# A vision-transformer tower with a top-k feed-forward part: an earlier table store, a search whose arithmetic moves between engines, and a subtraction in four operations

## The diff under test

- The store of a table chunk is issued two steps earlier in SyncE's order.
- POOL's subtraction of a split image is four operations, one per plane, in place of one.
- The copy of an image's normalisation factors (`keep_ln`) is ScalarE's instead of VectorE's.
- The search's next bound and trial values are computed by ScalarE; VectorE keeps the verdict of a round. In group 0 VectorE counts one trial and ScalarE the other, in another place of the step; in group 1 ScalarE counts both.
- In the first stage TensorE's part of the search stands after the projection instead of before it.

```diff
 # SyncE, step m
-                if 0 <= m - TAB_FROM - 4 < CHUNKS:
-                    store_tab(m - TAB_FROM - 4)
+                if 0 <= m - TAB_FROM - 2 < CHUNKS:
+                    store_tab(m - TAB_FROM - 2)
 # POOL, low_x(n)
-                pool.tensor_tensor(x_l[0:KX, n % XBUF, :, :, :], by_pairs(n), x_h[0:KX, n % XBUF, :, :, :],
-                                   ALU.subtract).then_inc(x_l_ready, 1)
+                for a in range(JH // 2):
+                    last = pool.tensor_tensor(x_l[0:KX, n % XBUF, a, :, :], by_pairs(n)[:, a, :, :],
+                                              x_h[0:KX, n % XBUF, a, :, :], ALU.subtract)
+                last.then_inc(x_l_ready, 1)
 # ScalarE
+            def keep_ln(m, c):
+                act.wait_ge(ln_ready, c)
+                nc.scalar.activation(ffn_ln[0:HALF, m, :, :], ln[0:HALF, 2, :, :], ACT.Copy).then_inc(ffn_ln_kept, 1)
+            def next_trials(g, r):
...
+                if turn > FIRST_TURN[starts - 1]:
+                    act.wait_ge(kept_ready, g * ROUNDS + r)
+                    nc.scalar.activation(bound[:, :], steps_up[:, :], ACT.Identity, bias=bound[:, :],
+                                         scale=sizes[turn - 1]).then_inc(bound_ready, 1)
+                    act.wait_ge(bound_ready, passed + 1)
+                else:
+                    act.wait_ge(search_ready, 2 * g + starts)
+                nc.scalar.activation(trials[:, :], offsets[:, turn, :], ACT.Identity, bias=bound[:, :],
+                                     scale=1.0).then_inc(trial_ready, 1)
             def count_signs(g, r):
...
+                if g == 1:
+                    nc.scalar.activation(signs[0], key, ACT.Sign, bias=trials[:, 0:1], scale=-1.0,
+                                         accum_out=counts[:, 0:1])
+                nc.scalar.activation(signs[1], key, ACT.Sign, bias=trials[:, 1:2], scale=-1.0,
                                      accum_out=counts[:, 1:2]).then_inc(count_act, 1)
 # VectorE
-            def keep_ln(m, c):
-                dve.wait_ge(ln_ready, c)
-                nc.vector.tensor_copy(ffn_ln[0:HALF, m, :, :], ln[0:HALF, 2, :, :]).then_inc(ffn_ln_kept, 1)
-            def narrow(g, r):
...
-                nc.vector.tensor_scalar(
-                    next_trials[:, :], offsets[:, turn + 1, :],
-                    bound[:, :], None, ALU.add).then_inc(next_ready, 1)
-                dve.wait_ge(total_done, rounds + 1)
+            def verdict(g, r):
+                dve.wait_ge(total_done, g * ROUNDS + r + 1)
                 nc.vector.scalar_tensor_tensor(out=kept[:, :], in0=cross(0, TRIALS), scalar=1.0,
                                                in1=limits[:, :], op0=ALU.mult, op1=ALU.is_lt,
                                                accum_out=steps_up[:, :]).then_inc(kept_ready, 1)
...
-                nc.vector.scalar_tensor_tensor(out=trials[:, :], in0=size.to_broadcast([P, TRIALS]),
-                                               scalar=steps_up[:, :], in1=next_trials[:, :], op0=ALU.mult,
-                                               op1=ALU.add).then_inc(trial_ready, 1)
-                nc.vector.scalar_tensor_tensor(out=bound[:, :], in0=size, scalar=steps_up[:, :], in1=bound[:, :],
-                                               op0=ALU.mult, op1=ALU.add).then_inc(bound_ready, 1)
 # VectorE, first stage: the count ahead of attention_products, no keep_ln
+                choose_count(0, n - SELECT_FROM)
                 if on(6):
                     attention_products(n - 6, p)
...
-                if on(8):
-                    keep_ln(n - 8, n)
 # TensorE, first stage
-                choose(0, n - SELECT_FROM)
                 if on(7):
                     project(n - 7, (n - 7) % 2)
+                choose(0, n - SELECT_FROM)
```

More of the change, by code:

```diff
@@ L113, in vit_tower @@
         unread = [below.bitcast(U16)[:, t * FQ:(t + 1) * FQ] for t in range(2)]
-        signs = tied.bitcast(F16)[:, 0:FQ]
+        signs = [tied.bitcast(F16)[:, t * FQ:(t + 1) * FQ] for t in range(2)]
         lo_T = sb("lo_T", [P, NG, B], I32)
@@ L193, in vit_tower @@
         others = sb("others", [P, 1])
-        offsets = sb("offsets", [P, LOW_ROUNDS + 1, TRIALS])
-        step_size = sb("step_size", [P, LOW_ROUNDS])
+        offsets = sb("offsets", [P, LOW_ROUNDS, TRIALS])
         limits = sb("limits", [P, TRIALS])
-        first_limits = sb("first_limits", [P, TRIALS])
-        weights = sb("weights", [P, TRIALS])
+        first_limits = sb("first_limits", [P, GROUPS, TRIALS])
+        weights = sb("weights", [P, GROUPS, TRIALS])
         trials = sb("trials", [P, TRIALS])
-        next_trials = sb("next_trials", [P, TRIALS])
         kept = sb("kept", [P, TRIALS])
@@ L312, in vit_tower @@
         bound_ready = sem("bound_ready")
-        next_ready = sem("next_ready")
+        search_ready = sem("search_ready")
         wtok_h_ready = sem("wtok_h_ready")
@@ L385, in sel_span, with turn_of @@
             return ps[rows, CROSS, SEL_AT:SEL_AT + SPAN]
+        sizes = [float((TRIALS + 1) ** (LOW_ROUNDS - 1 - r)) for r in range(LOW_ROUNDS)]
+        FIRST_TURN = LOW_ROUNDS - HIGH_ROUNDS, 0
+        def turn_of(r):
+            return r + FIRST_TURN[0] if r < HIGH_ROUNDS else r - HIGH_ROUNDS
         def members(g):
@@ L517, in _ @@
             for r in range(LOW_ROUNDS):
-                size = float((TRIALS + 1) ** (LOW_ROUNDS - 1 - r))
-                pool.memset(step_size[:, r:r + 1], size)
                 for t in range(TRIALS):
-                    pool.memset(offsets[:, r, t:t + 1], (t + 1) * size - 0.5)
-            pool.memset(offsets[:, LOW_ROUNDS, :], 0.0)
+                    pool.memset(offsets[:, r, t:t + 1], (t + 1) * sizes[r] - 0.5)
             pool.memset(ones, 1.0)
@@ L702, in copy_w2T @@
                 last.then_inc(w2T_ready, 1)
-            def count_signs(g, r):
-                act.wait_ge(trial_ready, g * (ROUNDS + 2) + r + (1 if r < HIGH_ROUNDS else 2))
-                nc.scalar.activation(signs, key, ACT.Sign, bias=trials[:, 1:2], scale=-1.0,
+            def next_trials(g, r):
+                starts = 1 if r < HIGH_ROUNDS else 2
+                turn = turn_of(r)
+                passed = g * (ROUNDS - 2) + r - starts
+                if turn > FIRST_TURN[starts - 1]:
[7 more added lines that the diff above has]
+                                     scale=1.0).then_inc(trial_ready, 1)
+            def count_signs(g, r):
+                act.wait_ge(trial_ready, g * ROUNDS + r + 1)
+                if g == 1:
+                    nc.scalar.activation(signs[0], key, ACT.Sign, bias=trials[:, 0:1], scale=-1.0,
+                                         accum_out=counts[:, 0:1])
+                nc.scalar.activation(signs[1], key, ACT.Sign, bias=trials[:, 1:2], scale=-1.0,
                                      accum_out=counts[:, 1:2]).then_inc(count_act, 1)
@@ L712, in sum_exponents @@
                 act.wait_ge(count_act, g * ROUNDS + HIGH_ROUNDS)
-                nc.scalar.activation(signs, dist, ACT.Exp, scale=1.0, accum_out=exp_sum[:, :]).then_inc(exp_sum_ready, 1)
+                nc.scalar.activation(signs[0], dist, ACT.Exp, scale=1.0, accum_out=exp_sum[:, :]).then_inc(exp_sum_ready, 1)
             def log_of_sum(g):
@@ L720, in choose @@
                 if 4 <= k < 4 + HIGH_ROUNDS:
+                    next_trials(g, k - 4)
                     count_signs(g, k - 4)
@@ L726, in choose @@
                 if 5 + HIGH_ROUNDS <= k < 5 + ROUNDS:
+                    next_trials(g, k - 5)
                     count_signs(g, k - 5)
@@ L754, in step1 @@
                     normalise_h1(n - 3, n)
+                if on(8):
+                    keep_ln(n - 8, n)
             high_x(0)
@@ L817, in _ @@
             nc.vector.memset(squares[:, :, :], 1.0)
[L819 to L822, removed]
+            for t, below_count, sign_sum in ((first_limits, K - 0.5, 2 * K - F - 0.5), (weights, 1.0, 2.0)):
+                nc.vector.memset(t[:, 0, 0:1], below_count)
+                nc.vector.memset(t[:, 0, 1:2], sign_sum)
+                last = nc.vector.memset(t[:, 1, :], sign_sum)
+            last.then_inc(fills_set, 1)
             def collect(k, m, source, ready):
@@ L990, in distances, with start_search @@
                 then(nc.vector.tensor_scalar(key, dist_bits[:, :, 1], 2 ** 15 - 1, None, ALU.bitwise_and))
[L991 to L995, removed]
+                then(nc.vector.tensor_copy(limits[:, :], first_limits[:, g, :]))
+            def start_search():
+                nc.vector.memset(bound[:, :], 0.0).then_inc(search_ready, 1)
             def count_below(g, r):
-                dve.wait_ge(trial_ready, g * (ROUNDS + 2) + r + (1 if r < HIGH_ROUNDS else 2))
+                dve.wait_ge(trial_ready, g * ROUNDS + r + 1)
                 nc.vector.tensor_scalar(unread[0], key, trials[:, 0:1], 0.0, ALU.is_lt, ALU.add,
                                         accum_out=counts[:, 0:1]).then_inc(count_ready, 1)
```

(49 more changed lines are left out.)

## The computation

```python
h = layernorm(patches(x) @ w_tok + b_tok) * gamma + beta          # 64 x 196 x 192
n = layernorm(h)
q, k, v = heads(n @ w_qkv)                                        # q, k normalised over the tokens
attn = (q * kT) / (196 + q * sum(kT))
h = h + (((v * kT) * attn) @ w_attn + b_attn)
n = layernorm(h)
score = relu(n.mean(tokens) @ w1.T) @ w2.T                        # 64 x 3072
mask = top_k(softmax(score), 768)
h = h + relu((n @ w_mfc) * mask) @ w_ffn.T
```

## Where the time went without the edit

| | |
|---|---|
| median of three runs | 1528.44 us |
| profiled execution | 1529.38 us, span 1527.6 us |
| PE / DVE / ACT / POOL busy | 78 / 72 / 51 / 51% of the span |

### One profiled run, no edit

How to read it: one execution, slowest core, us unless ns; L and a number is a source line. 1 busy time by engine, 2 the same in 40 slices (tenths; PEclk the granted TensorE clock), 3 DMA queues, 4 the chain that set the end, 5 groups by cost and what they waited for, 6 DMA issues and landing times. The chain is left out here.

```text
span 1527.6 us, 35772 instructions
## 1 busy us (share of the span) xinstructions
PE 1187.6 (78%) x12724; PEld 1099.1 (72%) x12724; DVE 1098.1 (72%) x3301; ACT 775.0 (51%) x2304; POOL 783.2 (51%) x899
## 2 busy tenths in 40 slices
PE   0746565676665689888778788589899899999998
PEld 0635464565564688777667677489889899999998
DVE  1625555444444688898888898689899988878784
ACT  2533333333333466665676665155665455555555
POOL 3713333333222465554544441377677777777774
PEclk9977767757767798999998997599999999999999
DMA  7953333333333366655444400356555566666664
GB/s 158 211 127 96 98 90 90 88 96 99 99 97 100 92 165 157 157 142 133 127 122 121 123 22 21 94 171 182 159 171 172 151 182 185 189 191 188 182 187 120
DMA packets 180038, 204.55 MB, mean 134 GB/s; under 512 B 25931, under 2 KB 161334, under 8 KB 179862
## 3 DMA queue, kind: packets, MB, share of 16 engines
q1 hardware_dynamic: 148118, 117.10, 30.3%
q0 software_dynamic: 24576, 75.52, 17.0%
q10 hardware_dynamic: 7168, 9.64, 2.1%
HBM read 168.56 MB, written 23.99 MB: 126 GB/s over the span
## 5 line engine op out<-in xcount | busy, mean ns | idle before, releaser
L602 POOL DMA_INDIRECT arena<-ffn_table,index x384 | 401.5, 1046 | 151.8 <-issue 103.3
L564 POOL TENSOR_TENSOR sqsk<-sums 128x2 f32<-128x2 f32 x64 | 12.7, 198 | 437.5 <-ACT act_junk L671 437.5
L1272 PE MATMUL ps<-wtok_h,split 128*98 128x192 f16 x768 | 214.5, 279 | 0.0
L1271 PE MATMUL ps<-wtok_l,split 128*98 128x192 f16 x768 | 214.1, 279 | 0.0
L1270 PE MATMUL ps<-wtok_h,split 128*98 128x192 f16 x768 | 213.3, 278 | 0.0
L1290 PE MATMUL ps<-hnT_h,wq_ah 128*128 128x196 f16 (+1 forms) x320 | 93.1, 291 | 148.9 <-ACT k L677 144.8
L1520 PE MATMUL ps<-arena,work 128*98 128x192 f16 x768 | 190.7, 248 | 11.5 <-DVE work L1210 11.0
L787 ACT ACTIVATE work<-ps 128x392 f16<-128x392 f32 x192 | 95.4, 497 | 198.9 <-PE ps L1296 189.3
L1522 PE MATMUL ps<-arena,work 128*98 128x192 f16 x768 | 190.4, 248 | 0.0
L1521 PE MATMUL ps<-arena,work 128*98 128x192 f16 x768 | 190.4, 248 | 0.0
L1290 PEld LDWEIGHTS ps<-hnT_h,wq_ah 128*128 128x128 f16 (+1 forms) x320 | 35.0, 109 | 187.8 <-issue 180.3
(11 more groups left out here) (230 smaller groups left out, 4186.5 us busy)
## 6 DMA issues: line engine op xcount, KB each, us to landing
landing<-in_x_dram SPq DMA_DIRECT2D x258, 196.0 KB, 4.0
work<-in_x_dram SPq DMA_DIRECT2D x126, 196.0 KB, 4.0
split<-split SPq DMA_DIRECT2D x192, 49.0 KB, 1.9
stream<-fresh ACTq DMA_DIRECT2D x64, 147.0 KB
h<-stream SPq DMA_DIRECT2D x64, 147.0 KB
out_dram<-fresh SPq DMA_DIRECT2D x64, 147.0 KB
arena<-ffn_table,index POOLq DMA_INDIRECT x384
ffn_table<-tab_rows SPq DMA_DIRECT2D x24, 192.0 KB, 4.1
```

The source lines that it names most:

```text
L602: pool.indirect_dma_start(gathered[g][:, s, :], None, table, bass.IndirectOffsetOnAxis(index[m % 2][:, s:s + 1], 0)).then_inc(rows_in[g], 16)
L1271: nc.tensor.matmul(o, x_h[:, u, j // 2, half, j % 2], wtok_l[:, j, :], start=False, stop=False)
L1272: last = nc.tensor.matmul(o, x_l[:, u, j // 2, half, j % 2], wtok_h[:, j, :], start=False, stop=(j == JM - 1))
```

## Timing with the edit

The kernel now needs 17.5% less time.

The changed kernel takes 1260.46 us (median of three runs, 1259.44 to 1262.89) against 1528.44 us: a ratio of 0.8245, 95% interval 0.8211 to 0.8278. The profiled execution has a span of 1261.1 us.

What follows compares the result with a forecast made beforehand. It saw three successive limits: ScalarE's wait for the table store, VectorE's stall behind POOL's subtraction, and a busy VectorE in the second stage. Savings of 205, 7, 26 and 12 us sum to 250: 1528 to 1278 us, predicted 1280, range 1238 to 1335.

Steps and rivals of the forecast that it cites:

- 22 steps of 9.4 us: Table-building image steps that meet the store wait: each saves 9.4 us, together given as 205 us.
- the table store: Table stage: store issued two steps earlier lands before ScalarE asks, ending its wait of 8.1 us a step.
- predicted table step of 10.6 us: Image step while the weight table is built: 20.0 us falls to 10.6 us, with extra table work but less stall.
- The granted clock: Table stage: the granted clock of 0.7 should rise with the denser work; no size given.
- The four pieces: POOL's subtraction: four shorter ones let VectorE in after about a quarter of 3.15 us, for perhaps 0.6 us more on POOL.
- twelve plain steps: First-stage steps without table or search: each gains about 0.6 us, 7 us in all.
- The mis-sized term: VectorE's stall behind POOL's subtraction (a 98x6 operation lasts 2.70 us); its relief in plain steps was put at 7 us.
- The search of the first stage: First-stage search steps fall from 11.4 to about 10.3 us, near TensorE's own work: 26 us over 24 steps.
- The failed step: Second stage: VectorE, 93% busy, loses its 1.0 us count and three small operations; 0.6 us over 20 rounds, 12 us gained.
- its slow case: Earlier store blocks SyncE, starving TensorE; ScalarE's two counts and longer subtraction add 0.5 us to other steps: about 1550 us; slower 0.015.

## Looking back

### Why the prediction was right in its sum and wrong in its second stage

The forecast was 1280 us within 1238 to 1335 us; measured were 1260.46 us. The sum holds because one term carried it and because misses of opposite sign partly cancelled, which was luck: up to its last images the first stage gained 64 us more than forecast (230 against 205 with the start and the table, 25.5 against 7, 46.5 against 26), and the second stage with the search lost 34 us where 12 us were to be gained. (The forecast's 22 steps of 9.4 us make 207 us, not 205; nothing hangs on it.)

**The main cause: the table store.** The prediction said that ScalarE waits for a store queued behind loads that belong to the next step, and that the store two steps earlier ends this wait. That is right. The store's move alone, on the kernel before, gave 1345.93 us, 184 of the 268 us; with the store alone put back to its old place, the changed kernel took 1500.8 us, so that all the rest together is worth 33 us without it. The other 51 us need both: in the table stage the rest gains 43 us once the store is moved and loses 8 us while it is not. The store closed a loop through four engines (POOL's subtraction, SyncE's moves, loads and store, ScalarE's table and sums, POOL's products), and the loop's 20 us were the step. The predicted table step of 10.6 us was measured at 9.7 us; the 205 us of the prediction stand against 206.7 us for images 0 to 20 and 23 us ahead of image 0. The granted clock rose, as forecast, from 0.69 (300 to 420 us before) to 1.00 (180 to 300 us after), and TensorE was busy for 66% of the earlier stretch and 89% of the later. But with the store moved alone the clock of the table stage was 0.88, and in the changed kernel with the subtraction joined again it was 0.88 too (130 to 330 us), so the last step of the rise came only with the pieces. What the clock alone is worth in time was not separated.

**The four pieces: right mechanism, a term too small.** The prediction let VectorE in after a quarter of the 3.15 us, for 0.6 us more on POOL. The pieces took 3.75 us, as said. But it gave only about 0.6 us to each of the twelve plain steps (those between table and search), 7 us; these gained 25.5 us, 2.1 us a step. With the pieces joined again the changed kernel took 1342.78 us, 82 us more: 44 of them in the table stage, 23 in the twelve plain steps. The mis-sized term is this stall. It was priced as VectorE's time, but where it fell on the normalisation factors ScalarE and TensorE waited too: with one subtraction ScalarE waited 27.4 us for these factors and TensorE 11.3 us for VectorE in 112 us of plain steps. With the pieces TensorE has no such wait there, and a plain step came down to 7.8 us, in which TensorE is busy throughout. VectorE still loses 0.9 us in a plain step and 1.8 us in a table step, since more than one operation meets a piece.

The Trainium skill, "SBUF — State Buffer", section "SBUF: two separate sides", says that VectorE and GpSimd share a pair of ports as an exclusive lock, held for the whole instruction, and that a VectorE operation with two SBUF inputs is among those that it stops while GpSimd reads SBUF. The traces agree: the same 98x6 operation takes 0.28 us alone; begun 0.5 us after the long subtraction it took 2.70 us and ended with it; with the pieces it took 0.70 us.

**The search of the first stage.** Forecast were 26 us, measured 46.5 us. With the pieces joined the stage took 235.4 us, against 270.7 us in the kernel before with only the store moved; so 35 us come from the copy on ScalarE, the lighter search on VectorE and the total behind the projection together, 10 us from the pieces. These three were not separated.

**The failed step: the second stage.** The prediction argued that VectorE was 93% busy there, that each round takes 1.0 us of counting and three small operations off it, and that 12 us follow. Measured was a loss of 34 us, 1.4 us a step. The prediction had named the two counts on ScalarE as a danger, but only in its slow case and, with the longer subtraction, at 0.5 us a step; the sum left out where that work goes. ScalarE's part of a round grew from one count to a bound, a set of trials and two counts, about 2.5 us, and stood ahead of the copies of gathered rows: TensorE's wait for them rose from 0.8 to 2.3 us each time. With one count back on VectorE the kernel took 1241.48 us, 23 of the 34 us. With all of ScalarE's part put behind the copies it took 1261.71 us, because TensorE then waited 2.0 us for the counts at the head of its next step. With TensorE's first products of a step, and VectorE's work on them, ahead of that wait as well it took 1218.25 us, and the 24 images with the search 206.5 us against 215.3 us before the change. So the cause is shown: TensorE, in its fixed order, stood still while ScalarE searched. The other 10 us, which remain with one count back, are probably the bound and the trials (0.6 us a round); these were not run apart.

The Trainium skill, "Perfetto Trace Analysis", section "Optimizing Scalar/DVE Operations", says that moving work from a saturated VectorE to ScalarE may make sense. The second stage does not bear that out as the move stood: VectorE was 93% busy, and the move cost 34 us until ScalarE's and TensorE's order was changed.

### What to carry to other kernels

Follow a long wait until it comes back to itself: a store behind the next step's loads was the last link of a loop through four engines, and only opening the loop shortened it, while a faster link elsewhere (shorter stalls) gave nothing. Price moved work by what stands behind it in the order of its new engine, and by what a third engine waits for meanwhile, not by how busy the old engine was. When a wait moves without becoming shorter, give the waiting engine work that does not need the result.

### What the runs showed of the hardware

With POOL's long subtraction in four pieces VectorE does get in between them: three operations in a row each waited for one piece (1.10 us in place of 0.41), though POOL had the next piece ready. Splitting costs 0.6 us for three more operations (3.75 us against 3.15). A 98x4 copy with one input was stopped just as an operation with two: with only the store moved it took 2.87 us at 413.0 us, 0.3 us after the long subtraction had begun, against 0.15 us where none ran. With ScalarE's search put behind its copies, a wait of TensorE that the profile calls "issue" was in truth one for ScalarE's count, seen only by laying the two timelines side by side.
